# Attention and linear layer on one core: the prologue's loads reordered, its weights split in halves, low parts moved to GpSimd, TensorE multiplying ones at first

**Trace summary.** How to read it: one execution, slowest core, us unless ns; L and a number is a source line. 1 busy time by engine, 2 the same in 40 slices (tenths; PEclk the granted TensorE clock), 3 DMA queues, 4 the chain that set the end, 5 groups by cost and what they waited for, 6 DMA issues and landing times.

```text
span 807.8 us, 20032 instructions
## 1 busy us (share of the span) xinstructions
PE 742.1 (92%) x6579; PEld 547.2 (68%) x6579; DVE 544.4 (67%) x1057; ACT 468.1 (58%) x808; POOL 452.0 (56%) x1174
## 2 busy tenths in 40 slices
PE   4599999998999989999899989999899998999883
PEld 3477766766776766767667667867677676676663
DVE  5754745778658785678767686587756777557537
ACT  4556746466646756567564666467564575646520
POOL 4146756367545575457664576365754476636840
PEclk9889989999999999999999999999999999999996
DMA  8300000000100001000010001000010000100000
GB/s 182 60 14 2 1 2 2 1 2 2 41 0 0 0 0 40 0 0 0 1 39 0 0 0 40 0 0 0 0 40 0 0 0 0 28 1 2 1 27 14
DMA packets 16086, 11.05 MB, mean 14 GB/s; under 512 B 1486, under 2 KB 15310, under 8 KB 15940
## 3 DMA queue, kind: packets, MB, share of 16 engines
q1 hardware_dynamic: 15382, 8.66, 4.2%
q0 software_dynamic: 640, 1.69, 1.2%
HBM read 8.26 MB, written 2.10 MB: 13 GB/s over the span
## 4 chain that ended last, share of the span: by engine, by line
PE 69%; DVE 16%; ACT 5%; issue 5%; POOL 2%; SPq 1%; DMA 1%; DVEq 0%; ACTq 0%; POOLq 0%
PE ps_scores L819 19%; PE ps_heads L834 12%; PE ps_work L857 10%; PE ps_work L872 7%; PE ps_work L765 6%; PE ps_work L766 5%; PE ps_work L767 5%; PE ps_work L846 4%; DVE tmp L1104 2%; ACT k_hi L620 2%; PE ps_work L844 2%; DVE qn L1164 2%; ACT r_s L605 1%; DVE kn L1164 1%; ACT v_sb L649 1%
## 5 line engine op out<-in xcount | busy, mean ns | idle before, releaser
L486 POOL TENSOR_SCALAR_AFFINE_SELECT probs<-probs 128x128 f32<-128x128 f32 (+1 forms) x512 | 132.2, 295 | 273.7 <-ACT probs L582 269.0
L582 ACT ACTIVATE probs<-ps_scores 128x1024 f32<-128x1024 f32 (+2 forms) x192 | 170.0, 886 | 81.9 <-PE ps_scores L819 81.3
L510 POOL TENSOR_TENSOR added<-added,probs 128x258 f32<-128x258 f32 (+2 forms) x384 | 165.3, 437 | 20.0
L834 PE MATMUL ps_heads<-probs,v_sb 128*64 128x512 f32 (+4 forms) x1280 | 156.9, 389 | 2.4 <-POOL probs L486 2.4
L834 PEld LDWEIGHTS ps_heads<-probs,v_sb 128*64 128x64 f32 x1280 | 82.0, 136 | 82.8 <-issue 69.9
L500 POOL TENSOR_TENSOR added<-probs 128x386 f32<-128x386 f32 x128 | 117.3, 937 | 0.0
L605 ACT ACTIVATE r_s<-ps_work 128x512 f32<-128x512 f32 x64 | 38.3, 599 | 123.1 <-PE ps_work L846 123.0
L1147 DVE TENSOR_REDUCE ss<-sq 128x16 f32<-128x1024 f32 x64 | 77.9, 1218 | 41.0 <-ACT sq L594 41.0
L819 PE MATMUL ps_scores<-q_hi,k_hi 64*128 64x512 f32 (+4 forms) x640 | 105.4, 325 | 0.0
L819 PE MATMUL ps_scores<-q_hi,k_lo 64*128 64x512 f32 (+4 forms) x640 | 94.1, 290 | 0.0
L819 PE MATMUL ps_scores<-q_lo,k_hi 64*128 64x512 f32 (+4 forms) x640 | 94.0, 290 | 0.0
(11 more groups left out here) (160 smaller groups left out, 1451.9 us busy)
## 6 DMA issues: line engine op xcount, KB each, us to landing
x_in<-in_L_attn_x_dram SPq DMA_DIRECT2D x8, 256.0 KB, 3.0
x<-in_L_attn_x_dram SPq DMA_DIRECT2D x8, 256.0 KB, 3.0
out_dram<-g_s SPq DMA_DIRECT2D x7, 256.0 KB, 2.4
heads<-in_L_attn_Wkv_dram SPq DMA_DIRECT2D x2, 512.0 KB, 5.6
k_rows<-in_krows_dram POOLq DMA_DIRECT2D x2, 493.9 KB, 12.1
heads<-in_L_attn_Wq_dram SPq DMA_DIRECT2D x1, 512.0 KB, 8.3
wout_sb<-in_L_attn_Wout_dram SPq DMA_DIRECT2D x1, 512.0 KB, 8.5
k_rows<-in_krows_dram POOLq DMA_DIRECT2D x2, 164.6 KB, 8.5
```

The lines of the kernel that those rows point to most:

```text
L486: last = pool.affine_select(out=tk, in_=tk, compare_op=ALU.is_ge, fill=0.0, base=0, pattern=[[1, width]], channel_multiplier=-1)
L510: pool.tensor_tensor(a[:, at:], a[:, at:], p[:, PCOL[kt]:PCOL[kt] + QN[kt]], ALU.add) \
L582: act.activation(probs_sb[v % 2][:, :, p0:p0 + CW[j]], ps_scores[:, k % 4:k % 4 + 2, 0:CW[j]], ACT.Exp) \
L834: mm = pe.matmul(ps_heads[HALF[half], Q0[kt]:], v_sb[:, kt, h0:h0 + DH], probs[u % 2][half][:, PCOL[kt]:PCOL[kt] + QN[kt]], start=(kt == 0 ...
```

**Old kernel.**

| | before |
|---|---|
| median of 3 runs | 808.53 us (807.69 to 813.25) |
| profiled execution's own time | 809.39 us |
| its span in the profile | 807.8 us |
| busy: PE, PEld, DVE, ACT, POOL | 742.1, 547.2, 544.4, 468.1, 452.0 us |
| mean granted clock of TensorE | 0.978 |

**Task.**

```python
B, N, DIM, H, DH, NNULL = 8, 512, 128, 16, 64, 2      # as drawn for this case

def attn(x, norm_g, norm_b, Wq, Wkv, q_scale, k_scale, null_kv, Wout):   # x: (8, 512, 128)
    xn = layernorm(x) * norm_g + norm_b
    q = (xn @ Wq) in 16 heads of 64
    k, v = split(x @ Wkv) in 16 heads of 64
    k, v = two null keys and values of each head put ahead of k, v      # 514 keys
    q, k = l2norm(q) * q_scale, l2norm(k) * k_scale
    sim = q @ k.T * 8.0 + slope[head] * -abs(j - i)                     # ALiBi
    sim = where(causal, -max, sim)
    return (softmax(sim) @ v) @ Wout

def ffn(x, weight, bias):           # blocks of 32 rounded to a grid of fp6, then a linear layer
    return quantised(x) @ quantised(weight).T + bias

x = x + layernorm(attn(layernorm(x), ...))
x = x + layernorm(ffn(layernorm(x), weight, bias))
```

**Modification.** x is loaded first and ident before the weights; the weights of k and q come in two halves of 512 columns each (`K_A`, `K_B`, `Q_A`, `Q_B`), v in one piece. g and b have a semaphore of their own. ScalarE makes the high parts of the halves in another order; VectorE makes the low parts of `K_A` and `Q_A` only, and GpSimd those of `K_B`, `Q_B` and v, in its prologue ahead of `set_rows`. GpSimd fills `ones_sb` first, and TensorE starts with 12 multiplications of ones by ones, whose result nothing reads. GpSimd's loads of the ALiBi rows wait for `K_B` instead of all of q's weights.

```diff
--- before.py
+++ after.py
@@ -298,11 +298,12 @@
         ps_work = psum("ps_work", [128, 3, 512])
 
         ident_in, consts_in, late_in = sem("ident_in"), sem("consts_in"), sem("late_in")
-        weights_in = [sem(f"weights_in{i}") for i in range(3)]
+        weights_in = [sem(f"weights_in{i}") for i in range(5)]
+        gb_in, ones_set = sem("gb_in"), sem("ones_set")
         rows_in, rows_late, wout_in = sem("rows_in"), sem("rows_late"), sem("wout_in")
         x_loaded, x1_loaded, out_stored = sem("x_loaded"), sem("x1_loaded"), sem("out_stored")
         cleared = sem("cleared")
-        w_high, w_low = sem("w_high"), sem("w_low")
+        w_high, w_low = ([sem(f"{n}{i}") for i in range(5)] for n in ("w_high", "w_low"))
         work_filled = [sem(f"work_filled{i}") for i in range(3)]
         work_evacuated = [sem(f"work_evacuated{i}") for i in range(3)]
         x_high = [sem(f"x_high{k}") for k in range(2)]
@@ -362,9 +363,19 @@
                 search()
             return flag
 
-        N_CONST, N_LATE, N_ROWS = 7, 3, 4
+        N_CONST, N_LATE, N_ROWS = 5, 3, 4
         HALF = [slice(0, DH), slice(DH, 128)]
         BIAS = [slice(0, PAD + 1), slice(DH, DH + PAD + 1)]
+        K_A, Q_A, K_B, Q_B, V_ALL = range(5)
+        WEIGHTS = {K_A: (0, slice(0, 512), w_k), Q_A: (1, slice(0, 512), w_q), K_B: (0, slice(512, 1024), w_k),
+                   Q_B: (1, slice(512, 1024), w_q), V_ALL: (2, slice(0, 1024), w_v)}
+
+        def part(i):
+            return w_in[:, WEIGHTS[i][0], WEIGHTS[i][1]]
+
+        def halves(i):
+            return [w[:, WEIGHTS[i][1]] for w in WEIGHTS[i][2]]
+
         block = ctx.enter_context(nc.Block())
 
         @block.sync
@@ -375,19 +386,21 @@
             def one(t, b):
                 return t[bass.ds(b, 1)].rearrange("b p t d -> p (b t) d")
 
+            sp.dma_start(x_in[:], one(x_t, 0)).then_inc(x_loaded, 16)
             for i, t in enumerate((q_scale, k_scale)):
                 sp.dma_start(scale_rows[:, DH * i:DH * i + DH], t.rearrange("(a n) -> a n", a=1)).then_inc(scales_in, 16)
-            sp.dma_start(x_in[:], one(x_t, 0)).then_inc(x_loaded, 16)
-            sp.dma_start(w_in[:, 0, :], wkv[:, 0:1024]).then_inc(weights_in[0], 16)
             sp.dma_start(ident[:], c_ident).then_inc(ident_in, 16)
-            sp.dma_start(w_in[:, 1, :], wq).then_inc(weights_in[1], 16)
-            sp.dma_start(g_sb[:], norm_g.rearrange("(p a) -> p a", a=1)).then_inc(consts_in, 16)
-            sp.dma_start(b_sb[:], norm_b.rearrange("(p a) -> p a", a=1)).then_inc(consts_in, 16)
+            sp.dma_start(part(K_A), wkv[:, 0:512]).then_inc(weights_in[K_A], 16)
+            sp.dma_start(g_sb[:], norm_g.rearrange("(p a) -> p a", a=1)).then_inc(gb_in, 16)
+            sp.dma_start(b_sb[:], norm_b.rearrange("(p a) -> p a", a=1)).then_inc(gb_in, 16)
+            sp.dma_start(part(Q_A), wq[:, 0:512]).then_inc(weights_in[Q_A], 16)
+            sp.dma_start(part(K_B), wkv[:, 512:1024]).then_inc(weights_in[K_B], 16)
             for rows in HALF:
                 sp.dma_start(qs_sb[rows, :], q_scale.rearrange("(p a) -> p a", a=1)).then_inc(consts_in, 16)
                 sp.dma_start(ks_sb[rows, :], k_scale.rearrange("(p a) -> p a", a=1)).then_inc(consts_in, 16)
             sp.dma_start(ones2[:], c_ones2).then_inc(consts_in, 16)
-            sp.dma_start(w_in[:, 2, :], wkv[:, 1024:2048]).then_inc(weights_in[2], 16)
+            sp.dma_start(part(Q_B), wq[:, 512:1024]).then_inc(weights_in[Q_B], 16)
+            sp.dma_start(part(V_ALL), wkv[:, 1024:2048]).then_inc(weights_in[V_ALL], 16)
             sp.dma_start(wf_sb[:], weight).then_inc(late_in, 16)
             sp.dma_start(bias_sb[:], bias.partition_broadcast(128)).then_inc(late_in, 16)
 
@@ -451,6 +464,7 @@
         @block.gpsimd
         def _(pool):
 
+            pool.memset(ones_sb[:], 1.0).then_inc(ones_set, 1)
             null4 = null_kv.rearrange("(u a) (n c) d -> c a n d u", a=2, c=2)
             for half in range(2):
                 for n in range(NNULL):
@@ -460,10 +474,10 @@
             pool.memset(null_v[:], 0.0).then_inc(cleared, 1)
             for t in [t[:] for t in xlnT]:
                 pool.memset(t[:, 0:NNULL].bitcast(F32), 0.0)
-                pool.memset(t[:, NNULL + N:].bitcast(F32), 0.0)
-            pool.memset(ones_sb[:], 1.0).then_inc(cleared, 1)
-
-            pool.wait_ge(weights_in[1], 16)
+                cleared_x = pool.memset(t[:, NNULL + N:].bitcast(F32), 0.0)
+            cleared_x.then_inc(cleared, 1)
+
+            pool.wait_ge(weights_in[K_B], 16)
             for s, loaded in enumerate((rows_in, rows_late)):
                 pairs = slice(0, 2) if s == 0 else slice(2, PAIRS)
                 for half in range(2):
@@ -529,6 +543,10 @@
                 pool.sem_inc(rows_set, 1)
 
             def prologue(c):
+                for i in (K_B, Q_B, V_ALL):
+                    pool.wait_ge(w_high[i], 1)
+                    high, low = halves(i)
+                    pool.tensor_tensor(low, part(i), high, ALU.subtract).then_inc(w_low[i], 1)
                 set_rows(c, PAIRS)
 
             def body(c):
@@ -648,22 +666,23 @@
                         act.wait_ge(work_filled[bank], n + 1)
                         act.activation(v_sb[:, t, cols], ps_work[:, bank, :], ACT.Copy).then_inc(work_evacuated[bank], 1)
 
-            def split_weights(k, parts):
-                act.wait_ge(weights_in[k], 16)
-                act.activation(parts[0][:], w_in[:, k, :], ACT.Copy).then_inc(w_high, 1)
+            def high_weights(i):
+                act.wait_ge(weights_in[i], 16)
+                act.activation(halves(i)[0], part(i), ACT.Copy).then_inc(w_high[i], 1)
 
             def prologue(c):
                 rstd_of(var_ready, 0, var, lnv, var_ln, rstd, rstd_ready)
                 rstd_of(var_ready, 1, var, lnv, var_ln, rstd, rstd_ready)
-                split_weights(0, w_k)
+                high_weights(K_A)
                 act.wait_ge(cleared, 2)
                 high_x(c, 0)
-                act.wait_ge(consts_in, 16 * N_CONST)
+                high_weights(Q_A)
+                act.wait_ge(gb_in, 32)
                 high_x(c, 1)
-                split_weights(1, w_q)
                 squares(c, 5)
                 roots(c, 5)
                 squares(c, 6)
+                high_weights(K_B)
                 high_k(c, PAIRS)
                 act.wait_ge(null_ready, 2)
                 act.activation(null_r[:], null_sq[:], ACT.Ln).then_inc(null_ln, 1)
@@ -672,10 +691,11 @@
                 roots(c, 6)
                 high_k(c, PAIRS + 1)
                 squares(c, 7)
+                high_weights(Q_B)
                 act.wait_ge(qk_scaled, 1)
                 high_q(c, PAIRS)
                 roots(c, 7)
-                split_weights(2, w_v)
+                high_weights(V_ALL)
                 act.wait_ge(late_in, 16 * N_LATE)
 
             def body(c):
@@ -748,6 +768,9 @@
                 pe.wait_ge(consts_in, 16 * N_CONST)
                 each_pair(pe, one_pair)
 
+            pe.wait_ge(ones_set, 1)
+            for i in range(12):
+                pe.matmul(ps_scores[:, 3, 0:128], ones_sb[:], ones_sb[:], start=True, stop=True)
             if_large(pe, search)
 
             def use_work(c, *key):
@@ -773,7 +796,9 @@
                 cols = slice(128 * (v % PAIRS), 128 * (v % PAIRS) + 256)
                 early = isinstance(c, Prologue) and u > 5
                 if isinstance(c, Prologue) and u < 7:
-                    pe.wait_ge(w_low, 1 if what == "k" else 2)
+                    pe.wait_ge(w_low[K_A if what == "k" else Q_A], 1)
+                if c.first and u in (1, 2):
+                    pe.wait_ge(w_low[K_B if what == "k" else Q_B], 1)
                 if not early:
                     use_work(c, "tok", u)
                     pe.wait_ge(work_evacuated[1], c.late(u))
@@ -955,7 +980,7 @@
                     if c.behind(u - 1):
                         sums(c, u - 1)
                     if c.first and u == 0:
-                        pe.wait_ge(w_low, 3)
+                        pe.wait_ge(w_low[V_ALL], 1)
                         pe.wait_ge(late_in, 16 * N_LATE)
                     if u != 6:
                         fill(c, c.place(MIDDLE, u))
@@ -1076,6 +1101,7 @@
                     sown.check(S_STEPS)
 
                 dve.wait_ge(consts_in, 16 * N_CONST)
+                dve.wait_ge(gb_in, 32)
                 dve.tensor_tensor(qk_scale[:], qs_sb[:], ks_sb[:], ALU.mult).then_inc(found, 1)
                 dve.wait_ge(found, 3)
                 dve.tensor_scalar(qk_scale[:], qk_scale[:], SCALE, None, ALU.mult).then_inc(found, 1)
@@ -1302,9 +1328,10 @@
                     if what == "xT":
                         evacuate_x(c, t)
 
-            def low_weights(k, parts):
-                dve.wait_ge(w_high, k + 1)
-                dve.tensor_tensor(parts[1][:], w_in[:, k, :], parts[0][:], ALU.subtract).then_inc(w_low, 1)
+            def low_weights(i):
```

(11 more changed lines are left out.)

**Forecast.** The prediction took the kernel, where the change acts, to be bound by a chain of small steps before the scores, not by TensorE; 808.5 - 1.1 - 0.3 (warmer clock) + 0.6 (GpSimd) = 807.7 us, range 805.4 to 809.6.

**After the run.** The edit cost 3.1% of the run time.

| | before | after |
|---|---|---|
| median of 6 runs | 808.27 us | 833.83 us (829.97 to 839.83) |
| ratio to before | | 1.031, 95% interval 1.026 to 1.036 |
| profiled execution: span, mean granted clock | 807.8 us, 0.978 | 838.2 us, 0.950 |
| PE busy | 742.1 us | 761.9 us |

The kernel became 3.1% slower, about 25 us, where a gain of 0.8 us was forecast; the profiled execution is the slowest of the six. The prologue can't hold that: its first scores began 0.93 us later than before. The lines after that answer to the earlier trace rows are these, in the timeline of the kernel after (start us, us, engine, line, operation, [idle before, releaser]).

What follows compares the result with a forecast made beforehand.

Steps and rivals of the forecast that it cites:

- What is gained before the scores shifts everything behind it; the other 777 us are untouched.: Chain of small steps before the scores at 30.19 us: gains there shift all later work, worth microseconds at most.
- With x first, VectorE starts 0.3 us earlier.: Start of prologue: VectorE waited 1.21 us for x; loading it first gains 0.3 us, as scale rows now come behind.
- With only g and b waited for, 0.8 us goes.: ScalarE's read of the turned, normalised x before the first projection: no wait for the last small constant, 0.8 us saved.
- 1.1 us earlier had been forecast: First projection, at 13.57 us before: forecast to move by about 1.1 us through the gains ahead of it.
- TensorE idles between the multiplications by ones and the projection, so they gain almost nothing.: Early multiplications before the projections: TensorE idles for microseconds in between, so its raised clock counts for almost nothing.
- the 0.3 us that the sum took off for a warmer clock: TensorE in the prologue: a little of the warmer clock from the early multiplications, counted as 0.3 us gained.
- GpSimd's low part of V may hold back its signal for the first scores by 1.3 us, half of which is counted.: GpSimd before the first scores: subtraction estimated at 2.5 us, to 31.5 us, 1.3 us late; 0.6 us loss counted.
- The slowest case that was named: First scores and values: full 1.3 us delay, TensorE idles, then lower clock costs about 1 us more: 809.7 us.

**Why the prediction was wrong.**

The main cause: the 12 early multiplications are 48 more instructions ahead of TensorE's loop over the batches, and at its new place the loop's code is loaded anew in every turn. With those instructions put into a branch of the old kernel that is never taken, so that nothing more was executed, it took 838.55 us instead of 809.66; with 208 more such instructions in the new kernel, it took 810.97 instead of 833.83.

- **"What is gained before the scores shifts everything behind it; the other 777 us are untouched."** This is the step that failed, and with it the range. The instructions of the loop were untouched, but not their place in the program. Each of the five turns that follow a jump back took 6.4 us more on average. Of these 5.2 us lie at the jump: a pause of 2.7 to 3.3 us ("issue", with 9 loads of 16 KB of code in the turn, against at most one in all five turns before), then projections and scores at a granted clock of 0.50. The other 1.3 us come from a further fall of the clock in each turn, behind a later pause. The old kernel had such a fall in one of its five turns, and the new one without the early multiplications in all five, both without those loads; so these 1.3 us are not shown to come from the loads. Five times 6.4 us is 32 us, less 1.7 us by which the profiled execution was ahead until the first store: the 30.4 us between the two spans.
- **With x first, VectorE starts 0.3 us earlier.** Wrong in sign. The 1.21 us ahead of VectorE's first work on x were put down to the load of x in the old trace. In the new one x was issued first and the gap is again 1.21 us, from the end of the check of the scales (is_large, 4.55 + 0.14) to 5.90, now put down to "issue": the step from the check to the prologue takes 1.21 us by itself. x landed at about the same time in the old kernel (1.64 + 2.8 us), so to have it earlier could gain nothing. What set the start of the check were the scale rows, and these now come behind x: VectorE's first product of them began at 4.06 us instead of 2.57. VectorE began on x 1.49 us later.
- **With only g and b waited for, 0.8 us goes.** Right in its mechanism, and nearly in size: from the start of the second turn of x to ScalarE's reading of it took 1.89 us before (10.81 to 12.70) and 1.21 us after (12.34 to 13.55), and the releaser is now TensorE. The gain of 0.7 us was smaller than the loss from the scale rows, so the first projection came at 14.43 us instead of 13.57, where 1.1 us earlier had been forecast.
- **TensorE idles between the multiplications by ones and the projection, so they gain almost nothing.** Right. The first four turns of x, at 9.16 us, took 0.63 us at the higher clock (granted 1.00 from 6 to 9 us; 1.11 us before), but after 2.5 us of idleness the next four took 1.12 us, and the first projection ran as slowly as before (0.55 us for 256 columns). The kernel with the multiplications and a well-placed loop and the kernel without them took 810.97 and 810.46 us, so the 0.3 us that the sum took off for a warmer clock is shown by no run.
- **GpSimd's low part of V may hold back its signal for the first scores by 1.3 us, half of which is counted.** The size of the subtraction was right, 2.39 us for the estimated 2.5. The delay did not come: the scores began at 31.12 us, while the subtraction ran until 32.62 (30.23 + 2.39; GpSimd's spans in the profile are rough). GpSimd's signal, which stands behind the subtraction in its program and which the scores wait for, was thus out before its end.

The slowest case that was named, a late signal and a TensorE at the lower clock at 809.7 us, lay itself just above the stated range, and no case put anything into the turns of the loop.

Leaving the loop's place aside, the change is worth nothing that can be measured: a ratio of 1.002 with an interval of 0.999 to 1.006, where 807.7 us had been forecast. In the three traces with the change the first scores come at 30.70 to 31.12 us; in the two of the old code, with and without instructions that are never run, at 29.67 and 30.19 us. So they came later, where 0.8 us earlier had been forecast.

What stays open: at which instruction the loop stops fitting wasn't tried; shown are a place that fits, one 48 instructions on that doesn't, and one 256 on that fits again. That the loads are of TensorE's code follows from the run in which never-run instructions were added to TensorE's program alone: their queue (queue 8) went from 1 to 44 packets from 210 to 700 us, the other queue for code (queue 14) from 26 to 25. Why the clock falls once more in a turn, and in some turns of the fast kernels but not in others, was not looked into.

**What to carry to other kernels.**

A few instructions put ahead of a large loop can cost far more than their execution: compare the instruction queues in the DMA view, turn by turn, and look for a pause by "issue" at the seam of two turns, before believing that a loop is untouched. Here the loop could be put back into a good place by code that is never run. When two loads change places, ask what else the next instruction waited for: the profile names one releaser, and another wait may have ended at nearly the same time.

**What the runs showed of the hardware that was not expected.**

TensorE ran a loop of some 1760 instructions (818 weight loads, as many matmuls and 126 others in the trace of a turn) again and again from code that it held: 7 loads of 16 KB in the first turn, then at most one in five turns. With the same loop 48 instructions further on it loads 9 in each turn and pauses for 2.7 to 3.3 us at each jump back; 256 instructions further on it holds it again. 1760 instructions in 7 pieces make an estimated 250 a piece.

The Trainium skill (Runtime: NRT & Kernel Launch, Instruction fetch mechanics) gives TensorE a memory of 128 KiB for code, refilled in blocks of 16 KiB or 256 instructions, and says that a taken branch to code outside the current window of two such pages must wait until that code is fetched. The pause at the jump back and the pieces of 16 KB agree with that. By these figures an estimated 8 blocks fit, fewer than the 9 loaded per turn in the slow kernels, which agrees too. The same section has the memory as only 2 cache lines; here five turns ran on 7 blocks loaded once, more than two, and the measurement decides.

The loss was larger than the pause, as the granted clock fell behind it: at the seam shown, 2.9 us of standing still and then 3.2 us at 0.50, while the work up to the next scores, 2.0 us at 1.00 in the kernel before, took 3.5 us.
